# A graph kernel whose first hop gathers the edges of two more blocks, and makes its carries eight at a time

### Which function is being tuned?

```python
# 6250 nodes, 100000 edges, 256 features
dinv = rsqrt(deg)                       # 0 where deg is 0
norm = dinv[row] * dinv[col]
def hop(h, _):
    msg = h[row] * norm[:, None]
    return segment_sum(msg, col, num_segments=n), None
h, _ = scan(hop, x, None, length=2)
logits = h @ W.T + b
out = layernorm(x + log_softmax(logits, axis=1))
```

### What was edited?

The first hop's plan now has `FIRST[0]` = 116 dense groups and 80 turns in place of 124 and 72; the second hop keeps its split. Blocks 18 and 19 (`NF` = 18) get their edges by the gathers of the 8 extra turns and are no longer multiplied in the first hop. The cost of a turn that the plan fills goes from 650 to 570. `first_of_hop` and `next_of_hop` are cut so that the extra turns add only to rows of blocks from 18 on. The carries of eight units are made by one VectorE instruction, into a buffer of their own. Most of `lower_chunk(1, c)` is put into the last turns; the order in which chunks are rounded and stored now ends with the last chunk. VectorE runs everything in one branch where it had three; the last lowering for the first hop's table, `lower_chunk(0, NC - 1)`, is moved from before the codes to among them.

```diff
-STEP_COST, SCATTER_COST, TENSOR_TURN, SCALAR_TURN = 21, 100, 650, 650
+STEP_COST, SCATTER_COST, TENSOR_TURN, SCALAR_TURN = 21, 100, 570, 650
+LOWER_AT, CARRIES = 3, 8
...
-    entry_ends, step_ends = plan.turns(SPARSE)
+    NF = NM - 2
+    FIRST = [min(g for g in range(0, DENSE, 2) if plan.upper[TILES * (g + 2)] >= P * NF), DENSE]
+    TURNS = [NG - FIRST[0], SPARSE]
+    EXTRA = FIRST[1] - FIRST[0]
+    entry_ends, step_ends = plan.turns(TURNS[0])
...
-        in_turn = [c for c in range(NC) if c != MIXED] + [MIXED]
+        in_turn = [c for c in range(NC - 1) if c != MIXED] + [MIXED, NC - 1]
...
+        def lowered_at(c):
+            passed = min(t for t in range(TURNS[0]) if step_ends[t + 1] >= min(NF * NB, (NF - 1) * NB + CHUNK * max(
+                NC if d == MIXED else d + 1 for d in in_turn[:in_turn.index(c) + 1])))
+            built_by = min(t for t in range(TURNS[0]) if entry_ends[t + 1] == NE)
+            return max(passed, built_by) + 2
...
+        def carry_of(e):
+            u = e - SHARED
+            return carry[:, u // CARRIES % 2, u % CARRIES, :]
...
-            for g in range(DENSE, NG):
-                gather(hop_table[0], hop_rows, HOP_SLOTS, DENSE, "h0_gathered", "h0_scattered", 1, g)
+            for g in range(FIRST[0], NG):
+                gather(hop_table[0], hop_rows, HOP_SLOTS, FIRST[0], "h0_gathered", "h0_scattered", 1, g)
...
-                for turn in range(SPARSE):
+                for turn in range(TURNS[k]):
...
-                if k == 0:
-                    for b in range(NB):
-                        multiply(NM - 2, b)
-                        multiply(NM - 1, b)
...
-                    act.wait_ge(S["h0_multiplied"], NM)
+                    act.wait_ge(S["h0_multiplied"], NF)
...
-                if a == tile_entries[e][0] and plan.carried(e):
-                    nc.vector.tensor_scalar(carry[a % CODES][:, :], wide[:, 0:NB], carry_c[:, e - SHARED:e - SHARED + 1],
-                                            None, ALU.is_equal)
+                u = e - SHARED
+                if a == tile_entries[e][0] and u >= 0 and u % CARRIES == 0:
+                    many = min(CARRIES, NE - e)
+                    nc.vector.tensor_tensor(carry[:, u // CARRIES % 2, 0:many, :],
+                                            wide[:, 0:NB].unsqueeze(1).to_broadcast([P, many, NB]),
+                                            carry_c[:, u:u + many].unsqueeze(2).to_broadcast([P, many, NB]), ALU.is_equal)
...
                 if k == 0:
+                    dve.wait_ge(S["node_rows"], rows_until(NC - 1))
                     for a in range(CODES_AHEAD):
                         make_codes(a)
                     for e in range(SHARED):
...
+                        if e == LOWER_AT:
+                            lower_chunk(0, NC - 1)
                     add_column(SHARED - 1)
...
+                        for c in in_turn[:-1]:
+                            if turn == lowered_at(c):
+                                lower_chunk(1, c)
...
-                for c in in_turn[:-2]:
-                    lower_chunk(1, c)
-                for m in range(NM - 2, NM):
-                    add_dense(0, m)
-                dve.wait_ge(S["h0_dense_added"], NM)
-                for t in range(NM - 2, CHUNK * (MIXED + 1)):
-                    scale_row(t)
-                for c in in_turn[-2:]:
-                    lower_chunk(1, c)
+                for c in in_turn:
+                    if c == NC - 1 or lowered_at(c) >= TURNS[0]:
+                        lower_chunk(1, c)
```

More of the change, by code:

```diff
@@ L288, in gnn_kernel @@
                 ("last_scale", "last_mean", "last_less", "last_shift", "less_top", "sums", "lse")))
-        NODE_AT, CODES_AT, CODE_ROOM = 101952, 102784, 1952
+        NODE_AT, CODES_AT, CODE_ROOM = 101952, 102784, 1824
         assert 91712 + STEP * HP * 4 <= NODE_AT
@@ L294, in gnn_kernel @@
         low_hot = [at(f"low_hot{n}", where + 1568, [P, P], F16) for n, where in enumerate(codes_at)]
-        carry = [at(f"carry{n}", where + 1568 + 256, [P, NB], F16) for n, where in enumerate(codes_at)]
+        carry = at("carry", 115072, [P, 2, CARRIES, NB], F16)
+        assert 4 * CARRIES * NB <= 117120 - 115072
         code_base = at("code_base", 112800, [P, NE])
         code_base_i = code_base.bitcast(I32)
-        assert 2 * NB * WIDEST <= 1568 and 256 + 1568 + 2 * NB <= CODE_ROOM and CODES_AT + CODES * CODE_ROOM <= 112800
+        assert 2 * NB * WIDEST <= 1568 and 256 + 1568 <= CODE_ROOM and CODES_AT + CODES * CODE_ROOM <= 112800
         assert 99904 + 5 * ROW <= 112800 and 112800 + 4 * NE <= 115072
@@ L354, in gnn_kernel @@
         next_row = sb("next_row", [P, NG])
-        first_of_hop = sb("first_of_hop", [P, SPARSE])
-        next_of_hop = sb("next_of_hop", [P, SPARSE])
+        first_of_hop = sb("first_of_hop", [P, TURNS[0]])
+        next_of_hop = sb("next_of_hop", [P, TURNS[0]])
         agg = sb("agg", [P, NB + 1, HP])
@@ L498, in gnn_kernel @@
         MIXED = (NM - 1) // CHUNK
-        in_turn = [c for c in range(NC) if c != MIXED] + [MIXED]
-        assert MIXED * CHUNK <= NM - 2 and complete[MIXED] > DENSE >= complete[MIXED - 1]
+        in_turn = [c for c in range(NC - 1) if c != MIXED] + [MIXED, NC - 1]
+        assert MIXED * CHUNK <= NF < MIXED * CHUNK + CHUNK and complete[MIXED] > DENSE and complete[MIXED - 1] <= FIRST[0]
+        def lowered_at(c):
[3 more added lines that the diff above has]
+            return max(passed, built_by) + 2
         LAST = [2, 3, 0, 4, 1, 5, NC - 1]
@@ L724, in load_x3 @@
                 sp.dma_start(last_rows(q), by_block(x3_saved, whole_rows(c))).then_inc(S[f"x3_moved{c}"], 16)
-            sp.wait_ge(S["h0_multiplied"], NM)
+            sp.wait_ge(S["evac_done"], NE)
             sp.wait_ge(S["w_l_stored"], 16)
@@ L1030, in build @@
                     if carried:
-                        last = nc.tensor.matmul(banks[:, of[0], 0:NB], low_hot[(a - 1) % CODES][:, :], carry[a % CODES][:, :],
+                        last = nc.tensor.matmul(banks[:, of[0], 0:NB], low_hot[(a - 1) % CODES][:, :], carry_of(e),
                                                 start=False, stop=closes, skip_group_check=True)
@@ L1057, in multiply @@
                     last.then_inc(S["h0_multiplied"], 1)
-                elif m == NM - 1 and b % CHUNK == CHUNK - 1:
+                elif m == NF - 1 and b % CHUNK == CHUNK - 1:
                     last.then_inc(S["part_free"], 1)
@@ L1075, in multiply_late @@
                         if i < BLOCKS + 2:
-                            pe.wait_ge(S["h0_dense_added"], NM)
+                            pe.wait_ge(S["h0_dense_added"], NF)
                         else:
@@ L1149, in hop @@
                             scatter_hop(k, turn, place_in // 2)
-                if k == 0:
-                    for b in range(NB):
-                        multiply(NM - 2, b)
-                        multiply(NM - 1, b)
             def gather_far(k, g):
                 for j in range(TILES):
-                    n = TILES * (DENSE * k + g) + j
+                    n = TILES * (FIRST[0] * k + g) + j
                     pe.wait_ge(S["far_ready"], n + 1)
@@ L1174, in gather_far @@
                     add_block(NB - 1, False, True)
-                pe.wait_ge(S["far_copied"], TILES * (DENSE * k + g) + TILES)
+                pe.wait_ge(S["far_copied"], TILES * (FIRST[0] * k + g) + TILES)
             def scatter_everywhere(k, g, spread_by, rows_of):
@@ L1195, in hop_anywhere @@
                 pe.wait_ge(S[f"h{k}_part_ready"], NB)
-                with pe.Fori(0, DENSE) as g:
+                with pe.Fori(0, FIRST[k]) as g:
                     gather_far(k, g)
@@ L1204, in scatter_near @@
                     pe.wait_ge(S[f"h{k}_gathered{n}"], 16 * TILES * (i + 1))
-                    scatter_everywhere(k, DENSE + HOP_SLOTS * i + n, hot_half,
+                    scatter_everywhere(k, FIRST[k] + HOP_SLOTS * i + n, hot_half,
                                        lambda j: [hop_rows[:, n, j, H * half:H * (half + 1)] for half in range(2)])
                     pe.sem_inc(S[f"h{k}_scattered"], 1)
-                with pe.Fori(0, SPARSE // HOP_SLOTS) as i:
+                with pe.Fori(0, TURNS[k] // HOP_SLOTS) as i:
                     for n in range(HOP_SLOTS):
                         scatter_near(i, n)
-                for n in range(SPARSE % HOP_SLOTS):
-                    scatter_near(SPARSE // HOP_SLOTS, n)
+                for n in range(TURNS[k] % HOP_SLOTS):
+                    scatter_near(TURNS[k] // HOP_SLOTS, n)
                 if k == 1:
@@ L1694, in split_rows @@
                                                     place[:, 0:1], ALU.is_gt))
-                nc.vector.tensor_single_scalar(first_of_hop[:, :], first_row[:, DENSE:NG], 1.0 / UPPER, ALU.mult)
-                nc.vector.tensor_single_scalar(next_of_hop[:, :], next_row[:, DENSE:NG], 1.0 / UPPER, ALU.mult)
```

(92 more changed lines are left out.)

### What does the profiler show before the change?

One profiled execution on the slowest core, in us unless ns is written; L12 is line 12 of the kernel. 1 busy time (PEld: TensorE's weight loads), 2 busy tenths in 40 slices (PEclk: granted clock), 3 DMA queues, 4 the chain that ended last, 5 costly groups with the idle time before them and its releaser, 6 DMA issues.

```text
span 2581.1 us, 51283 instructions
## 1 busy us (share of the span) xinstructions
PE 2344.6 (91%) x16049; PEld 1839.5 (71%) x16049; DVE 2103.8 (82%) x5174; ACT 1490.2 (58%) x2727; POOL 1652.4 (64%) x1581
## 2 busy tenths in 40 slices
PE   6889999999999999999999996588999999999973
PEld 3369999999999999898988886134555554555542
DVE  6658888888889988999889999899898884456664
ACT  1147777777777777677777776354477671012232
POOL 0267777777777776676766763255565672777773
PEclk9989999999999999999999998799999999999986
DMA  6455555555555555555555553244545645666652
GB/s 214 178 180 171 171 167 169 170 171 171 166 169 163 170 168 166 169 159 168 172 170 166 168 168 97 90 114 120 153 131 153 158 116 169 234 232 229 207 152 87
DMA packets 276291, 422.45 MB, mean 164 GB/s; under 512 B 127634, under 2 KB 198692, under 8 KB 274004
## 3 DMA queue, kind: packets, MB, share of 16 engines
q0 software_dynamic: 90368, 281.11, 36.6%
q1 hardware_dynamic: 170028, 116.99, 15.5%
q10 hardware_dynamic: 15656, 21.30, 2.4%
HBM read 354.91 MB, written 64.37 MB: 162 GB/s over the span
## 4 chain that ended last, share of the span: by engine, by line
PE 53%; DVE 19%; issue 8%; ACT 7%; POOL 7%; DMA 4%; DVEq 1%; ACTq 0%; SPq 0%; POOLq 0%
PE banks L966 15%; POOL gathered L791 7%; PE banks L1054 6%; PE banks L943 4%; PE banks L1080 3%; PE banks L850 3%; PE banks L1028 3%; PE banks L940 3%; ACT hidden_hi L1290 2%; DVE codes L1993 2%; PE banks L941 2%; PE banks L953 2%; PE banks L954 2%; PE banks L980 2%; PE banks L982 2%
## 5 line engine op out<-in xcount | busy, mean ns | idle before, releaser
L791 POOL DMA_INDIRECT gathered<-p_table,src_t x784 | 799.1, 1019 | 402.3 <-DVE gate L1772 211.8
L791 POOL DMA_INDIRECT gathered<-hop_table,src_t x576 | 582.2, 1011 | 369.6 <-issue 154.8
L966 PE MATMUL banks<-w_hi,hidden_hi 128*128 128x256 f32 x1568 | 460.5, 294 | 25.4 <-DVE hidden_lo L1761 25.0
L966 PE MATMUL banks<-w_hi,hidden_lo 128*128 128x256 f32 x1568 | 443.3, 283 | 0.0
L966 PE MATMUL banks<-w_lo,hidden_hi 128*128 128x256 f32 x1568 | 443.2, 283 | 0.0
L1426 ACT CAST counts<-banks 128x686 f32 (+3 forms) x382 | 295.4, 773 | 180.1 <-PE banks L1028 80.8
L1297 ACT CAST msg_hi<-room 128x512 fp32r<-128x512 f32 x392 | 241.8, 617 | 228.8 <-DVE room L1780 228.8
L1761 DVE SCALAR_TENSOR_TENSOR hidden_lo<-banks,hidden_hi 128x512 fp32r<-128x512 f32 x392 | 269.9, 689 | 90.6 <-ACT hidden_hi L1290 88.9
L966 PEld LDWEIGHTS banks<-w_hi,hidden_hi 128*128 128x128 f32 x1568 | 299.4, 191 | 35.6 <-DVE hidden_lo L1761 35.0
L1028 PE MATMUL banks<-codes,low_hot 128*128 128x343 f16 (+3 forms) x958 | 240.1, 331 | 79.4 <-DVE codes L1993 62.8
L1311 ACT ACTIVATE gate<-gate 128x512 f32<-128x512 f32 x392 | 241.0, 632 | 110.1 <-DVE gate L1772 110.0
(11 more groups left out here) (225 smaller groups left out, 5279.4 us busy)
## 6 DMA issues: line engine op xcount, KB each, us to landing
ea<-in_edge_attr SPq DMA_DIRECT2D x196, 128.0 KB, 3.6
counts_saved<-counts SPq DMA_DIRECT2D x16, 1568.0 KB, 9.8
ring<-counts_saved SPq DMA_DIRECT2D x16, 1568.0 KB, 7.6
gathered<-p_table,src_t POOLq DMA_INDIRECT x784
p_table<-p_t ACTq DMA_DIRECT2D x48, 256.0 KB, 3.1
hop_table<-parts SPq DMA_DIRECT2D x12, 896.0 KB
gathered<-hop_table,src_t POOLq DMA_INDIRECT x576, 3.1
x_saved<-x_room SPq DMA_DIRECT2D x7, 896.0 KB, 5.8
```

What stands on the lines that cost most here:

```text
L791: pool.indirect_dma_start(out=rows[:, n % slots, j, :], out_offset=None, in_=table[:, :], in_offset=bass.IndirectOffsetOnAxis(ap=src_t[:, ...
L966: last = nc.tensor.matmul(banks[:, 4 + half, j % 2 * H:(j % 2 + 1) * H], lhs, rhs, start=False, stop=n == len(products) - 1, skip_group_ch ...
```

### How long did it take before?

| | |
|---|---|
| measured time | 2580.26 us, median of 3 runs (2578.82 to 2582.18) |
| profiled execution | 2583.57 us, span 2581.1 us |
| busy in the span | PE 2344.6 us (91%), DVE 2103.8 (82%), ACT 1490.2 (58%), POOL 1652.4 (64%) |
| chain that ended last | PE 53%, DVE 19%, issue 8%, ACT 7%, POOL 7%, DMA 4% |

### Did it help?

New time over old: 0.9988, so close to no change.

The changed kernel takes 2576.75 us (median of 33 runs, 2572.02 to 2582.42) beside 2579.87 us for the kernel before (34 runs): a ratio of 0.9988, 95% interval 0.9983 to 0.9993. That is about 3 us faster; 2551 us had been forecast. The profiled execution took 2576.19 us, with a span of 2574.4 us.

What follows compares the result with a forecast made beforehand. TensorE was taken to bound most of the first hop, VectorE its start. Tail -21, start -9, carries -5, extra turns +9 gave -26 us, about -29 with the branch: 2551 us, 2538 to 2567 in 8 cases of 10.

Steps and rivals of the forecast that it cites:

- the start and the carries: First hop's start: codes begin up to 13 us earlier, 9 counted; carries fall from 92.4 to 24 us, 5 counted.
- eight more turns at the price of their matmuls: First hop: eight added turns of eight matmuls, 1.89 us each, at most 15 us, pipelined nearer 8 to 10.
- the tail gives back 21 us: From the last scatter's end to the store: 29.6 us before, some 8 us after, so about 21 us saved.
- the branch between the hops: Between first and second hop: a few us saved, taking the sum from -26 to about -29 us.
- The way to the other side: Gathers or evacuation waits pace turns: eight more cost 49 us against 35 gained, about 2594 us; slower by over 0.2%: 0.05.

### Why was the prediction wrong?

**The main cause.** Gathering the last two blocks in place of multiplying them costs time instead of saving it. The kernel with the early start (VectorE's single branch, with the last lowering among the codes) and the carries by eight, but with the 98 products left in, takes 2566.16 us; the whole change takes 2576.75 us, 10.6 us more. With the swap the last evacuation of counts comes 17.5 us later behind the edge layer (counted from ScalarE's last rows of it), because the work is dealt to more turns that hardly get shorter, and from there to the second hop's first gather only 8.8 us come back. The change is faster by 3 us only because its other two parts give 14.1 us. The 10.6 us belong to the swap as it was made, with the plan's lower budget per turn and the lowerings in the last turns; neither of these two was tried without the swap.

**Right: the start and the carries, as a sum.** I counted 9 us for the codes that begin sooner and 5 us for the carries, 14 together, and 14.1 were measured. The shares were off, and that they balance is luck: the carries alone gave 8.4 us (5.4 to 11.6), which leaves 5.7 for the start with the single branch. VectorE did begin its codes 13 us sooner in the trace (11 us beyond the offset of the edge layer), but the first evacuation came only 4.4 us sooner behind the edge layer, because ScalarE, done with its rounding at 1625.3, sat for 5.22 us marked "issue" before its own first instruction of the hop. In the trace of before, ScalarE waited 9.61 us there for TensorE's first builds, so a start-up time of its own could not show. The Trainium skill, in "Runtime: NRT & Kernel Launch", section "Instruction fetch mechanics", says that a taken branch whose target is not in the fetched window stalls the engine for a fetch; ScalarE leaves a branch at this place, so the 5.22 us agree with it, though no run here took that branch away.

**Wrong: eight more turns at the price of their matmuls, 8 to 10 us.** This is the step that failed. I had counted up to the end of the last scatter, and there they cost 28.1 us: it ends 538.0 us behind the edge layer with the swap and 509.9 us without. The matmuls themselves were not priced too low. The 1.89 us that I read for a scatter belong to a granted clock of 0.50 (1.2 GHz); at 1.00 a scatter takes 1.03 us, and two with nothing between them lie 0.87 us apart.

Up to the last evacuation the loss is 17.5 us, although TensorE's work up to there fell: seven more scatters of 0.87 us are 6.1 us, and 41 products less at 0.216 us (22 products and a scatter fill the 5.62 us from 2135.30 to 2140.92) are 8.9 us. I had read TensorE's busy 47 of 50 us as "TensorE sets every turn". But the plan's budget per turn went down with the change, from 650 to 570, and a turn only got shorter where TensorE set its length. A turn set by VectorE lasted 7.69 us with 3 products as with 7; one in which TensorE and ScalarE wait for each other lasted 8.09 us with 12 and 8.04 us with 15; only a turn set by TensorE shrank, from 6.03 to 5.60 us. From 1756 us on 63 turns were needed up to the last evacuation in place of 56, and their mean length fell only from 6.47 to 6.02 us. With fewer products as cover, TensorE's waits for ScalarE in the later turns rose from 9.5 to 15.0 us. The products taken out of the slow turns came back later, in turns of nothing but products and a scatter. Two runs bear this out. With the budget back at 650 the turns up to the last evacuation held the same work as without the swap, and it came within about 1 us of that kernel. Full budgets in the first 14 turns alone brought the 134th of 382 evacuations 9.5 us sooner and the last 6.3 us sooner.

The other 10.6 us of the 28.1 lie between the last evacuation and the end of the last scatter, 20.4 us in place of 9.8: 41 products (8.9 us) were still to be done there, and the last scatter waited 5.00 us for an add that stood behind lowerings in VectorE's order.

**Nearly right in itself: the tail gives back 21 us.** I had counted 29.6 us from the end of the last scatter to the last chunk's store before the change and some 8 us after it. It was 12.0 us in the changed kernel and 30.9 us in the kernel without the swap, so 18.9 us came back (17.6 against before). But the later end of the last scatter took more than that. From the last evacuation to the second hop's first gather, with what now lies in front of the last scatter, only 8.8 us came back (48.1 to 39.3). The run of 98 products had cover under it: about when it ended five of the seven chunks were rounded, lowered and on their way out, and after the last product only 15 us passed until the next hop's first gather. In the changed kernel 41 products still lie behind the last build, and six of the seven lowerings come behind them, some ahead of the last adds in VectorE's order; 28 us pass from the last product to that gather. It is not one floor but several. With the first turns given more products, the last product came 9.6 us sooner in the trace and the time stayed at 2576.03 us, since the scatters then waited 10.9 us for adds behind lowerings and 3.9 us for a gather. With the lowerings cut to 16 of 256 columns, 3.4 us went, and the last store took 9.92 us in place of 6.57, with the DMA engines full at 340 GB/s; the kernel without the swap gained about as much by the same cut, so the lowerings alone do not carry the loss. The Trainium skill, in "DMA: Bandwidth & Descriptors", section "Specifications", puts the limit of HBM for one core near 358 GB/s; the 340 GB/s are close to that, but no run here shows which limit holds the engines.

**Without a row: the branch between the hops.** The sum added a few us, about 3, for it. From the second hop's first gather to the end it was 401.6 us before and 400.3 us in the changed kernel, so about 1 us came.

**The way to the other side was the nearer one.** I had named it: gathers or evacuations pace the turns, so that eight more cost 49 us. As a whole that was too dark, with 28.1 us measured. Its mechanism, turns that another engine than TensorE sets, was found in the loop, with VectorE's codes, which it did not name, beside the evacuations; gathers set the pace at 5.0 us a turn only where turns were empty. With the budget at 650 and twelve empty turns the time was 2593.03 us. That this is close to the 2594 us that went with that way says little, since that plan is another one.

**What stays open.** Of the 10.6 us, 8.7 are found in the two traces' first hops and about 1 in the second. Why TensorE and ScalarE fall into step in some turns, with a store of counts running, was not tried apart; the chain of waits runs through that store in the changed kernel's turn of 8.09 us (9.02 us from 1858.33) and not through it in the other kernel's. How the loss in the tail divides between lowerings, adds, gathers and stores is not settled; each of two steps taken alone met the next.

### What carries over to other kernels?

Work taken from the busiest engine is worth time only in the stretches where that engine sets the pace; find those stretch by stretch, and don't thin out an engine's work in stretches that another engine sets, because it comes back later at full price. A run of products at the end of a stage is cover as well as cost: list what goes on beside it, since that is what stands at the end once it is gone. When a change has several parts, time the cheap ones alone; here they were worth 14 us, and the part that the change was named for took most of it back.

### What did the runs show of the hardware?

- An engine that reaches its next stage earlier can show a wait of its own that was hidden before: ScalarE's 5.22 us marked "issue" ahead of its first evacuation.
- The eight matmuls of a scatter took 1.03 us at a granted clock of 1.00 and 1.87 to 1.89 us at 0.50, where TensorE had waited 5.00 and 1.50 us just before.
- A comparison of 392 columns against two broadcast operands took 557 ns on VectorE, in place of eight of 257 ns each.
- The stores of the table, 0.9 MB a chunk, hold the DMA engines at a share of 1.04 and 340 GB/s when several chunks come together; the last chunk's store took 6.57 us in the changed kernel, and 9.92 us where it began while the engines were full.
